# VectorE's two-step loop, cut at another place of the step

## The diff under test

VectorE's step is split into `head` (up to the moments of the second attention's norm) and `tail` (from `divide3` on). The work and its order are the same, and so are the waits. Steps 0 to 3 and the head of step 4 are written out ahead of the loop; an iteration is the tail of an even step, an odd step and the head of the next even step; the tail of step 14 and steps 15 to 18 follow. The loop still makes five iterations, and the other engines' loops are unchanged.

```diff
@@ -777,14 +777,14 @@
                 nc.vector.scalar_tensor_tensor(out=bias2[:], in0=nmaxr2[:], scalar=1.0 / 16.0, in1=row2_16[:],
                                                op0=ALU.mult, op1=ALU.add).then_inc(max2, 1)
 
-            def run(t, odd):
+            def head(t, odd):
                 wait_weights(dve, t)
                 if fixed(t) and t == 1:
                     dve.wait_ge(pool_ready, 8)
                     prepare_constants()
                     rest1_of(t, 0, "Pq")
                     rest1_of(t, 1, "Pk")
-                a, b, c1, c = (t - LAG[x] for x in ("A", "B", "C1", "C"))
+                a, b, c = (t - LAG[x] for x in ("A", "B", "C"))
                 for j in range(N_SC1):
                     if on("A", t) and j < 4:
                         row_maxima(j, 4, nmax1[:, 0, 4 * j:4 * j + 4], scores1, N_SC1 * a + j + 1, max1)
@@ -842,6 +842,9 @@
                     norm_stats(1, Y2, ln2)
                     norm_aggregate(1, ln2, N_LN2 * b + 2)
                     norm_moments_twice(1, ln2, N_LN2 * b + 2)
+
+            def tail(t, odd):
+                a, c1, c = (t - LAG[x] for x in ("A", "C1", "C"))
                 if on("C1", t) and draining(t):
                     norm_XN(c1)
                 if on("C", t):
@@ -860,7 +863,19 @@
                     divide1(a, 0)
                     divide1(a, 1)
 
-            steps(dve, run)
+            for t in range(4):
+                head(t, t % 2)
+                tail(t, t % 2)
+            head(4, 0)
+            with dve.Fori(4, NB - 3, 2) as t:
+                tail(t, 0)
+                head(t + 1, 1)
+                tail(t + 1, 1)
+                head(t + 2, 0)
+            tail(NB - 2, 0)
+            for t in range(NB - 1, NB + LAG["C"]):
+                head(t, t % 2)
+                tail(t, t % 2)
 
 
         @block.tensor
```

## The program it belongs to

```python
x = _layernorm(x + windowed_attention(x))       # 16 heads of 16, window 128, prefix 16
x = _layernorm(x + cross_attention(x, ctx))     # 1 head of 256, causal
x = _layernorm(x + nested_attention(x))         # own layernorm ahead, 8 heads of 32, four groups of
                                                # tokens that use 256, 128, 64 and 32 features
```

```python
attn = softmax(einsum('bhqd,bhkd->bhqk', q, k) * scale)
attn_out = einsum('bhqk,bhkd->bhqd', attn, v)
```

## The kernel as it stood

| | |
|---|---|
| median of 3 runs | 684.1 us (681.92 to 685.38) |
| profiled execution | 685.32 us, span 683.6 us |
| TensorE busy | 647.6 us, 95% of the span |
| VectorE busy | 500.3 us, 73% |
| ScalarE, GpSimd busy | 348.1 us, 51%; 275.4 us, 40% |
| chain that ended last | PE 76%, DVE 11%, issue 5%, ACT 3%, DMA 2%, POOL 2% |
| granted clock of TensorE, mean | 0.984 |

### Profiler output for the unedited kernel

How to read it: one execution, slowest core, us unless ns; L and a number is a source line. 1 busy time by engine, 2 the same in 40 slices (tenths; PEclk the granted TensorE clock), 3 DMA queues, 4 the chain that set the end, 5 groups by cost and what they waited for, 6 DMA issues and landing times.

```text
span 683.6 us, 17921 instructions
## 1 busy us (share of the span) xinstructions
PE 647.6 (95%) x6141; PEld 462.9 (68%) x6141; DVE 500.3 (73%) x1820; ACT 348.1 (51%) x788; POOL 275.4 (40%) x492
## 2 busy tenths in 40 slices
PE   7899899999999999999999999999999999979785
PEld 5446577777767777677776777677777677757553
DVE  4647587888778787878868787777878787866462
ACT  2134636565554647455563656456464746526431
POOL 3132635444334535434343534334453543424311
PEclk9789999999999999999999999999999999999998
DMA  8851616153341616134151605225161524300000
GB/s 261 229 165 38 195 40 186 40 168 81 93 142 46 184 54 185 39 111 135 50 174 46 192 31 169 78 66 169 49 177 55 154 72 134 100 16 3 16 16 16
DMA packets 46893, 71.38 MB, mean 104 GB/s; under 512 B 3760, under 2 KB 39280, under 8 KB 43760
## 3 DMA queue, kind: packets, MB, share of 16 engines
q1 hardware_dynamic: 46832, 70.67, 35.0%
HBM read 41.30 MB, written 29.36 MB: 103 GB/s over the span
## 4 chain that ended last, share of the span: by engine, by line
PE 76%; DVE 11%; issue 5%; ACT 3%; DMA 2%; POOL 2%; SPq 0%; DVEq 0%; ACTq 0%; POOLq 0%
PE acc L875 8%; PE misc L881 7%; PE misc L875 7%; PE col_ps L1107 4%; PE acc L1135 4%; PE acc L1082 4%; PE row_ps L942 4%; PE misc L1159 3%; PE row_ps L875 2%; PE col_ps L1055 2%; PE row_ps L964 2%; PE misc L889 2%; PE row_ps L1115 2%; PE misc L1013 2%; PE acc L1140 2%
## 5 line engine op out<-in xcount | busy, mean ns | idle before, releaser
L437 POOL TENSOR_TENSOR rstd<-vare,minus_half 128x2 f32<-128x2 f32 (+1 forms) x48 | 38.7, 807 | 187.8 <-DVE nmean L647 147.8
L430 POOL TENSOR_TENSOR parts<-rest,parts 128x512 bf16<-128x512 f32 x32 | 38.0, 1192 | 154.2 <-ACT parts L494 154.2
L720 DVE CUSTOM_DVE_ANT_0 unused<-row_ps,CST 128x256 f32<-128x256 f32 x256 | 92.8, 420 | 8.1 <-issue 7.8
L588 ACT ACTIVATE PT<-col_ps 128x512 f32<-128x512 f32 x128 | 69.8, 601 | 24.6 <-PE col_ps L1109 24.6
L422 POOL TENSOR_SCALAR_AFFINE_SELECT PT<-PT 128x512 f32<-128x512 f32 x128 | 82.0, 641 | 0.0
L875 PE MATMUL acc<-XT,W 128*128 128x256 f32 x256 | 73.2, 395 | 0.1
L753 DVE RECIPROCAL rsum<-acc 128x128 f32<-128x128 f32 (+1 forms) x64 | 36.8, 615 | 31.3 <-PE acc L1082 31.2
L710 DVE TENSOR_REDUCE nmax<-row_ps 128x4 f32<-128x512 f32 x64 | 43.4, 680 | 20.7 <-PE row_ps L937 20.2
L942 PE MATMUL row_ps<-K,Q 96*128 96x256 bf16 x256 | 51.0, 282 | 1.5 <-DVE nmax L720 0.9
L875 PEld LDWEIGHTS acc<-XT,W 128*128 128x128 f32 x256 | 43.4, 191 | 13.3 <-issue 8.6
L588 ACT ACTIVATE PT<-row_ps 128x512 f32<-128x512 f32 x64 | 38.1, 595 | 23.7 <-PE row_ps L1115 23.7
(11 more groups left out here) (167 smaller groups left out, 1721.3 us busy)
## 6 DMA issues: line engine op xcount, KB each, us to landing
stacks_dram<-parts SPq DMA_DIRECT2D x32, 384.0 KB, 4.0
Q<-stacks_dram SPq DMA_DIRECT2D x16, 768.0 KB, 5.7
K<-stacks_dram SPq DMA_DIRECT2D x16, 768.0 KB, 5.6
stacks_dram<-parts SPq DMA_DIRECT2D x32, 256.0 KB, 3.8
XT<-in_xT SPq DMA_DIRECT2D x16, 256.0 KB, 5.6
stacks_dram<-parts SPq DMA_DIRECT2D x32, 128.0 KB, 4.1
XR<-in_x SPq DMA_DIRECT2D x16, 256.0 KB, 2.8
CT<-in_ctxT SPq DMA_DIRECT2D x16, 256.0 KB, 5.5
```

The costliest lines, as they stand in the source:

```text
L430: nc.gpsimd.tensor_tensor(parts[:, i, 2, :, :].rearrange("p m t -> p (m t)"), rest[:, i, :], parts[:, i, 1, :, :].rearrange("p m t -> p (m ...
L437: nc.gpsimd.tensor_tensor(rstd[:, i:i + norms, :], vare[:, i:i + norms, :], minus_half[:, 0:2 * norms].rearrange("p (n q) -> p n q", q=2), ...
L588: nc.scalar.activation(PT1[:, j // 3, j % 3, :], BANKS[COL_BANKS1[j % 3]], ACT.Exp, scale=0.25).then_inc(exp1, 1)
L720: last = nc.vector.tensor_tensor_reduce(unused[:, h, :], row_ps[:, (j + 1) % 2, u * S:u * S + S], mask_last[:], -1.0, 3.0e38, ALU.add, ALU ...
```

## Forecast, written ahead of the run

TensorE was taken to bound the kernel (95% busy, 76% of the chain). 1.42 less about 0.6 us gives 0.8 us a turn, 3.3 to 4.1 us in all: from 684.1 to about 680.5 us, range 676.5 to 684.5.

## On the chip

Faster: a run takes 0.85% less time than it did.

| | before | after |
|---|---|---|
| median, 13 runs each | 684.38 us | 678.76 us (676.31 to 682.68) |
| ratio | | 0.9915, 95% interval 0.9897 to 0.9932 |
| span of the profiled execution | 683.6 us | 677.0 us (execution 678.76 us) |
| chain that ended last | PE 76%, DVE 11%, issue 5% | PE 83%, DVE 7%, issue 3% |

Faster by 0.85% by the ratio; the two medians lie 5.6 us apart. The chain has lost what VectorE and "issue" held at the turns of the loop.

The account below looks back on a forecast made before the run.

Parts of the forecast that it names:

- the old place gives back 1.42 us a turn: At the loop's old turn, a step with the jump takes 39.81 us, one without 38.39; 1.42 us is all that returns.
- the jump does not vanish: Ahead of the last attention's division, a hole of 2.63 to 2.9 us makes the division start 0.8 to 1.1 us later.
- the forecast 0.45 to 0.75 us: At the first attention's products: with 0.37 us of slack, the later division holds TensorE up for about 0.45 to 0.75 us.
- net gain of 0.8 us a turn: Per jump back: 1.42 us returned at the old place less about 0.6 us lost at the new one.
- slower: Old place held as long by another engine, division's delay of 0.75 us five times: 687.9 us; chance of slower 0.09.
- the fall-through as a possible fifth turn: At the loop's end: leaving it may cost like the four jumps back, so the gain is 3.3 to 4.1 us.
- the size at the new place: Ahead of the last attention's division: a hole of 2.63 to 2.9 us, holding TensorE up for 0.45 to 0.75 us.
- the fallback: At the last attention's division: the hole fits under the old wait, so 1.42 us is gained five times, giving 677.0 us.

## Afterwards

### Why the prediction was right in its time and wrong in its mechanism

**The main cause.** VectorE's loop no longer has its code fetched at each turn. Before, each of the four turns (jumps back) brought five packets of about 8 KB and a hole of 2.6 to 2.8 us ahead of the first maxima, and a step with a jump back took 39.8 to 40.0 us instead of 38.4. After, the loop runs without a single fetch and all its steps take 38.4 us. Four times 1.4 to 1.6 us is 5.8 us; the medians lie 5.6 us apart (684.38 and 678.76, ratio 0.9915, 0.9897 to 0.9932). What removed the fetches is not the place in the step at which the loop is cut but the place of the loop in the program, some 85 instructions later because the head of one step now stands ahead of it. With the old cut alone and 75 instructions that do nothing ahead of it, the fetches went as well (16 packets instead of 35) and the kernel took 680.53 us, ratio 0.994 (0.992 to 0.996).

**Right: the old place gives back 1.42 us a turn.** It did, and a little more: the excess of the four steps with a jump was 1.59, 1.42, 1.45 and 1.37 us.

**Wrong: "the jump does not vanish", and a hole of 2.63 to 2.9 us moves to the division.** This is the step that failed. It read the hole as a price of jumping; it was the price of fetching code that was not there any more. In the changed kernel the division waits 1.80 us for TensorE, as before, and TensorE is not held up by the forecast 0.45 to 0.75 us. The forecast net gain of 0.8 us a turn was thus too small, and 680.5 us lay 1.7 us above the measured 678.76. Unused evidence lay in the profile of before: the instruction queue's 35 packets, two of them within 276 to 284 us, right at the hole. That the time still fell into the range of 676.5 to 684.5 us was in part luck: whether the code has to be fetched hangs on where the loop lies, which the forecast did not look at. With 48 more instructions ahead of it, the same cut took 701.72 us, and "slower" had a chance of 0.09.

**Wrong: the fall-through as a possible fifth turn.** The first step after the loop has its usual idling in both kernels, 0.55 us ahead of its maxima and 1.86 us ahead of the changed kernel's division; only the four jumps back of the old loop had a hole.

**Nearly right, but for a case that did not occur: the size at the new place with quiet DMA.** When the changed loop was moved by 48 instructions and the big copies were cut down, the fetches came back, the idling was 2.7 us and a turn cost 0.90 us, beside 2.63 to 2.9 and 0.45 to 0.75 forecast. With the copies at full size the same turn idled 5.3 to 6.2 us and cost 5.3 us, and the kernel took 701.72 us, 2.5% slower than before. So with the copies at full size the new place is the worse one if the code has to come: from 222 to 232 us of that kernel the DMA engines are 87% busy with copies, and 15% in the 8 us around the old place's hole. The packet that ends the wait came within a microsecond of the hole's start at the old place, and over four microseconds after it at the new one.

**Near the fallback, for another reason.** The prediction named 677.0 us, five turns at 1.42 us, in case the hole fits under the division's wait. The measured 678.76 lies 1.8 us from it, but nothing was hidden there; with a fetch, the wait of 1.8 us would not have covered even the quiet 2.7 us.

On such fetches the Trainium skill, "Runtime: NRT & Kernel Launch", section "Instruction fetch mechanics", says that a taken branch whose target is outside the window that the engine holds forces a fetch before execution goes on. The traces agree: the hole and the packets came and went together in all seven kernels that were run. The same section gives blocks of 16 KiB, 256 instructions; here the packets of this queue were about 8 KB (0.29 MB in 35), and moving the loop by 128 instructions left everything as it was (684.51 us, ratio 0.9991, 36 packets instead of 35), which fits blocks of half that size. What stays open is how many blocks are held and from which offset on the loop fits; only shifts by 0, 75 and 128 of the old loop and by 0 and 48 of the new one were run.

### What to carry to other kernels

When an engine idles at each turn of a long loop, look at the instruction queues in the profile: packets that repeat with the turns say that the code is fetched again, and then the loop's position in the program matters, and not only the place of the jump. A few dozen instructions ahead of the loop can remove the fetches, as 75 did here (680.53 us, ratio to before 0.994), or bring them back, as 48 did (701.72 against 678.76); so an edit ahead of a loop can move the time by up to some per cent for no reason of its own, and a comparison should look at those packets first. If the fetch can't be avoided, put the jump where the DMA engines are quiet.

### What the runs showed of the hardware that was not expected

- A fetch of VectorE's code competes with the program's own copies: about 2.7 us of idling where the copies kept the DMA engines 21 to 22% busy in the ten microseconds around the turn, 5.3 to 6.2 us where they kept them 83 to 87% busy, at the same instruction.
- Such a hole also costs TensorE's clock. In the kernel with the 6 us holes TensorE waited 4.14 us for the division at the first of them, and after it the granted clock was 0.57 of full, so mostly the lower of its two levels (1.2 and 2.4 GHz). Its first eight products show 1.08 us where the next such group shows 0.64. The rows are stretches of that kernel: us, busy time of PE, PEld, DVE, ACT and POOL (instructions), PEclk, DMA share, GB/s.

```profile
228.00:232.50 4.50, 0.37 (x3) 0.09 (x1) 2.43 (x7) 1.27 (x3) 2.15 (x6) 0.96 0.96 298
232.50:236.00 3.50, 3.49 (x28) 2.33 (x29) 1.63 (x6) 1.36 (x3) 0.73 (x2) 0.57 0.26 63
236.00:240.00 4.00, 4.00 (x49) 2.86 (x47) 2.95 (x12) 0.98 (x2) 1.98 (x6) 1.00 0.01 2
```
